# The narrowest diagonal score units take all 512 queries, and the row pieces beside them shrink from 28 to 22 a quad

## The diff under test

The units whose diagonal block is the last of its chunk (keys 384 to 511 of the chunk; two in a quad) form scores and U for all 512 queries; W, its mask, its square and its sum with the values stay at 128 queries, now at columns 384 to 511 of the slot. U's sum over the keys covers the 512 queries, so the row pieces leave those key blocks out: 16 pieces of one part, 4 of two parts of 256 and 2 of four parts of 128 a quad, where there were 16 of one part, 8 of 384 + 128 and 4 of 256 + 256. ScalarE and VectorE take these two units head by head instead of in pairs of heads. Outside the first three quads and the last, VectorE has 15 pieces a quad (19 before) and ScalarE 7 (9 before). The lists that place the pieces, the squares and the experts' turns in the units are drawn up anew.

```diff
@@ -56,40 +56,43 @@
     NS = len(STEPS)
     LOW = [max(0, P * j - HALF * c) for c, j in STEPS]
     DIAG = [P * j >= HALF * c for c, j in STEPS]
-    NARROW = [2 * (HALF - lo) <= HALF for lo in LOW]
+    WIDE = (3,)
+    FROM = [0 if DIAG[k] and lo // P in WIDE else lo for k, lo in enumerate(LOW)]
+    NARROW = [2 * (HALF - at) <= HALF for at in FROM]
     ENDS = [max(k for k in range(NS) if STEPS[k][0] == c) for c in range(CH)]
     ALL = NQ * NS
     MASKS = [0]
     for n in range(ALL):
         MASKS.append(MASKS[-1] + DIAG[n % NS])
 
-    BY_HEAD, MCOLS = [[] for _ in range(4)], TB - 1
-    for g in range(4):
-        short = []
-        for n in range(TB - 1):
-            k, w = P * (n + 1), T - P * (n + 1)
-            if w < HALF:
-                short.append((g, n, k, w, n))
-                continue
-            BY_HEAD[g].append([(g, n, k, HALF, n)])
-            if w > HALF:
-                short.append((g, n, k + HALF, w - HALF, TB - 1 + n))
-        while short:
-            a = short.pop(0)
-            fits = [b for b in short if a[3] + b[3] == HALF]
-            short.remove(fits[0])
-            BY_HEAD[g].append([a, fits[0]])
-    ONE_PART = "1212112112212112211122221111"
-    of_row = [[piece for g in (r, r + 2) for piece in BY_HEAD[g]] for r in range(2)]
-    of_parts = {(r, k): [piece for piece in of_row[r] if (len(piece) == 1) == (k == "1")] for r in range(2) for k in "12"}
-    PIECES = [of_parts[m % 2, k].pop(0) for m, k in enumerate(ONE_PART)]
-    MCOLS += (TB - 1) // 2
+    last_block = [m for m in range(CH * 2) if m not in WIDE][-1]
+    KINDS = "1122111144111122111111"
+    of_kind = {}
+    for r in range(2):
+        singles = [(g, t, HALF, HALF, TB + t) for g in (r, r + 2) for t in range(TB // CH)]
+        rest = [(g, c * TB // CH + m, P * (c * TB // CH + m + 1), P * (last_block - m), c * TB // CH + m)
+                for g in (r, r + 2) for c in range(CH) for m in range(last_block)]
+        rest.sort(key=lambda part: -part[3])
+        of_kind[r, "1"] = [[part] for part in singles]
+        for some in ("2", "4"):
+            of_kind[r, some] = []
+        while rest:
+            group, room = [], HALF
+            for part in list(rest):
+                if part[3] <= room:
+                    group.append(part)
+                    rest.remove(part)
+                    room -= part[3]
+            assert not room
+            of_kind[r, str(len(group))].append(group)
+    PIECES = [of_kind[m % 2, k].pop(0) for m, k in enumerate(KINDS)]
+    assert not any(of_kind.values())
+    MCOLS = TB + TB // CH
     NP = len(PIECES)
-    assert NP == sum(len(pieces) for pieces in BY_HEAD)
-
-    PLAN = ["AV", "AV", "VVAV", "AVVA", "V", "AV", "VV", "V", "V", "AV", "VVVA", "AVV"]
-    PLAN_EARLY = ["VV", "VV", "VAVV", "VVVA", "V", "VA", "VV", "V", "V", "VV", "VVVA", "VVA"]
-    PLAN_LATE = ["AV", "AV", "VVVA", "AVVA", "V", "VA", "AV", "V", "V", "VV", "VAVA", "VVA"]
+
+    PLAN = ["VA", "", "AVVV", "V", "V", "AV", "V", "VA", "V", "AV", "VAAV", "VV"]
+    PLAN_EARLY = ["", "VAV", "AVV", "V", "V", "AVV", "", "V", "AV", "VV", "VVA", "VVV"]
+    PLAN_LATE = ["", "", "VVAV", "V", "V", "VA", "", "AV", "VA", "AV", "VVAA", "VVVV"]
     EARLY, LATE = 3 * NS, ALL - NS
     plan = lambda n: (PLAN_EARLY if n < EARLY else PLAN if n < LATE else PLAN_LATE)[n % NS]
     PIECE_AT, PIECE_COUNT = [[] for _ in range(ALL)], [{"V": 0, "A": 0}]
@@ -99,12 +102,12 @@
             PIECE_COUNT.append({k: v + (k == e) for k, v in PIECE_COUNT[-1].items()})
     assert len(PIECE_COUNT) - 1 == NP * NQ
     PIECE_ENGINE = [e for of_n in PIECE_AT for _, e in of_n]
-    HEADS = [(1, 0, 3, 2) if (PIECE_AT[n][-1][0] % 2 == 0) else (0, 1, 2, 3) for n in range(ALL)]
+    HEADS = [(1, 0, 3, 2) if PIECE_AT[n] and (PIECE_AT[n][-1][0] % 2 == 0) else (0, 1, 2, 3) for n in range(ALL)]
     SCATTERS = TOPK * NT
     PER_STEP = 2
-    POOL_SQUARES = [(0, 1), (0,), (0,), (0, 1), (0, 1), (1,), (1,), (0,), (0,), (0,), (0,), (0, 1)]
-    POOL_EARLY = [(), (), (), (), (1,), (1,), (), (), (), (), (), ()]
-    POOL_LATE = [(0,), (0,), (1,), (0, 1), (0, 1), (0,), (1,), (), (0,), (0,), (1,), (1,)]
+    POOL_SQUARES = [(1,), (0, 1), (0,), (0,), (0, 1), (1,), (1,), (0,), (0,), (0,), (0, 1), (0, 1)]
+    POOL_EARLY = [(), (), (), (0,), (1,), (1,), (), (), (), (), (0,), ()]
+    POOL_LATE = [(0,), (0,), (1,), (0,), (0, 1), (0,), (1,), (1,), (1,), (0,), (0,), (1,)]
     by_pool = lambda n, p: p in (POOL_EARLY if n * PER_STEP < SCATTERS else POOL_SQUARES if n < LATE else POOL_LATE)[n % NS]
     NU, AVLAG = 4, 2
 
@@ -116,8 +119,8 @@
     for p in range(NPAIR):
         TURNS += [("tx", p)] + [("m", i) for i in tiles_of(p)] + [("ga", p), ("gb", p), ("my", p)]
     FFN_FROM, FFN_TO = SCATTERS // PER_STEP + 3, ALL - 15
     FFN_AT, STEP_OF, left = [[] for _ in range(ALL + AVLAG + 2)], {}, list(TURNS)
     for n in range(FFN_FROM, FFN_TO):
         for _ in range((n not in WITHOUT) + (n in TWICE)):
@@ -127,7 +130,7 @@
 
 
     ROWS, BACK_AT, due = -1, [[] for _ in range(ALL)], []
-    ROOM = [0, 0, 2, 1, 1, 0, 2, 0, 2, 1, 0, 1]
+    ROOM = [0, 0, 1, 1, 1, 0, 2, 0, 3, 1, 0, 1]
     for n in range(ALL):
         due += [(p, m) for kind, p in FFN_AT[n - 1] if n and kind == "my" for m in [ROWS, *range(2 * len(tiles_of(p)))]]
         while due and len(BACK_AT[n]) < (ROOM[n % NS] if n < FFN_TO - 2 else 2):
@@ -371,14 +374,14 @@
         bank_of = lambda *who: bank[PLACE[who] % NBANK // 2][:, PLACE[who] % NBANK % 2, :]
         def score(n, k):
 
-            w = HALF - LOW[n % NS]
+            w = HALF - FROM[n % NS]
             if not NARROW[n % NS]:
                 return bank_of("score", 4 * n + k)[:, 0:w]
             return bank_of("score", 4 * n + k % 2)[:, k // 2 * (HALF // 2):k // 2 * (HALF // 2) + w]
 
         def score_pair(n, r):
 
-            return bank_of("score", 4 * n + r).rearrange("p (g t) -> p g t", g=2)[:, :, 0:HALF - LOW[n % NS]]
+            return bank_of("score", 4 * n + r).rearrange("p (g t) -> p g t", g=2)[:, :, 0:HALF - FROM[n % NS]]
 
         piece = lambda m: bank_of("piece", m)
         acc = bank[3][:, 1, :]
@@ -409,10 +412,8 @@
             by_n = msum[:, :, :, :].rearrange("p (b q) g n -> p n b (q g)", b=B)
             bs = slice(b, b + 1)
             for n in range(TB):
-                if n == TB - 1:
-                    engine.memset(to[:, :, :, n], 0.0).then_inc(m_row, 1)
-                elif TB - 1 + n < MCOLS:
-                    engine.tensor_tensor(to[:, :, :, n], by_n[:, n, bs, :], by_n[:, TB - 1 + n, bs, :], ALU.add).then_inc(m_row, 1)
+                if n < TB // CH:
+                    engine.tensor_tensor(to[:, :, :, n], by_n[:, n, bs, :], by_n[:, TB + n, bs, :], ALU.add).then_inc(m_row, 1)
                 else:
                     engine.tensor_copy(to[:, :, :, n], by_n[:, n, bs, :]).then_inc(m_row, 1)
 
@@ -676,10 +677,10 @@
                         rows_of_pair(p)
                     else:
                         give_back(p, m)
-                slot, w = W[n % NU], HALF - LOW[n % NS]
+                slot, lo, w = W[n % NU], LOW[n % NS] - FROM[n % NS], HALF - FROM[n % NS]
                 if DIAG[n % NS] and n < ALL - 1:
                     pool.wait_ge(w_done, 4 * (n + 1))
-                    pool.affine_select(out=slot[:, :, 0:P], in_=slot[:, :, 0:P], compare_op=ALU.is_ge, fill=0.0, base=0,
+                    pool.affine_select(out=slot[:, :, lo:lo + P], in_=slot[:, :, lo:lo + P], compare_op=ALU.is_ge, fill=0.0, base=0,
                                        pattern=[[0, 4], [1, P]], channel_multiplier=-1).then_inc(w_mask, 1)
                 for p in range(2):
                     if by_pool(n, p):
@@ -689,7 +690,7 @@
                             pool.wait_ge(w_mask, MASKS[n + 1])
                         else:
                             pool.wait_ge(w_done, 4 * n + 2 * p + 2)
-                        some = slot[:, 2 * p:2 * p + 2, 0:w]
+                        some = slot[:, 2 * p:2 * p + 2, lo:w]
                         pool.tensor_tensor(some, some, some, ALU.mult).then_inc(r_ready[n % NU], 1)
                 if n >= BIAS_FROM and (n - BIAS_FROM) % 2 == 0 and (n - BIAS_FROM) // 2 < B:
                     x_and_bias((n - BIAS_FROM) // 2)
@@ -865,7 +866,7 @@
                             act.wait_ge(w_mask, MASKS[y + 1])
                         else:
                             act.wait_ge(w_done, 4 * y + 2 * p + 2)
-                        some = W[y % NU][:, 2 * p:2 * p + 2, 0:HALF - LOW[y % NS]]
+                        some = W[y % NU][:, 2 * p:2 * p + 2, LOW[y % NS] - FROM[y % NS]:HALF - FROM[y % NS]]
                         act.activation(some, some, ACT.Square).then_inc(r_ready[y % NU], 1)
 
             act.wait_ge(sums_in, 16 * (2 * NE + 2 + 4))
@@ -990,12 +991,13 @@
 
 
             def average(n, p, of_u):
-                q, (c, j), lo = n // NS, STEPS[n % NS], LOW[n % NS]
+                q, (c, j), at = n // NS, STEPS[n % NS], FROM[n % NS]
```

(19 more changed lines are left out.)

## The program it belongs to

```python
s = jnp.einsum('bhtd,bhsd->bhts', q, k)
s = s - s.mean(axis=-1, keepdims=True)
mad = jnp.abs(s).mean(axis=-1, keepdims=True) + 1e-06
s = s / mad * score_gain
causal = jnp.tril(jnp.ones((T, T), dtype=bool))
s = jnp.where(causal[None, None], s, jnp.asarray(-1000.0, s.dtype))
r = jnp.maximum(s, 0.0) ** POWER                      # POWER = 4
att = r / (r.sum(axis=-1, keepdims=True) + 1e-06)
y = jnp.einsum('bhts,bhsd->bhtd', att, v)
```

## Where the time went without the edit

| | before |
|---|---|
| time, median of 3 | 774.3 us (772.63 to 775.49) |
| the profiled execution's own time | 773.55 us, span 771.7 us |
| mean granted TensorE clock | 0.967 of full speed |
| TensorE matmuls, busy | 708.1 us (92%) |
| VectorE, busy | 672.6 us (87%) |
| ScalarE, busy | 632.4 us (82%) |
| GpSimd, busy | 586.0 us (76%) |
| the chain of work that ended last | TensorE 49%, GpSimd 17%, ScalarE 13%, VectorE 12%, issue 7% |

### Profiler output for the unedited kernel

How to read it: one execution, slowest core, us unless ns; L and a number is a source line. 1 busy time by engine, 2 the same in 40 slices (tenths; PEclk the granted TensorE clock), 3 DMA queues, 4 the chain that set the end, 5 groups by cost and what they waited for, 6 DMA issues and landing times.

```text
span 771.7 us, 23559 instructions
## 1 busy us (share of the span) xinstructions
PE 708.1 (92%) x8661; PEld 310.8 (40%) x8661; DVE 672.6 (87%) x1962; ACT 632.4 (82%) x1374; POOL 586.0 (76%) x594
## 2 busy tenths in 40 slices
PE   7988888788999999999999989999999999998885
PEld 6632221223444344444445334443434444442225
DVE  7668998989889898999888998889989898899982
ACT  3777998989888887888888978889888888788970
POOL 4004887876989889697878988788978979789880
PEclk8996998999999999999999999999999999999998
DMA  9876123166335433232534434052254623321388
GB/s 259 286 214 231 39 61 72 51 168 176 75 85 176 131 107 87 83 130 54 157 103 121 139 97 128 22 159 102 48 120 134 162 82 111 110 58 28 82 110 172
DMA packets 58371, 91.22 MB, mean 118 GB/s; under 512 B 8960, under 2 KB 41344, under 8 KB 58256
## 3 DMA queue, kind: packets, MB, share of 16 engines
q1 hardware_dynamic: 43200, 75.21, 34.6%
q0 software_dynamic: 10784, 12.53, 7.2%
q10 hardware_dynamic: 4272, 1.98, 0.9%
HBM read 61.29 MB, written 28.06 MB: 116 GB/s over the span
## 4 chain that ended last, share of the span: by engine, by line
PE 49%; POOL 17%; ACT 13%; DVE 12%; issue 7%; DMA 2%; DVEq 0%; ACTq 0%; SPq 0%; POOLq 0%
PE bank L996 19%; PE bank L1007 13%; POOL W L693 8%; DVE W L1349 8%; ACT U L848 6%; PE bank L1079 5%; PE bank L1088 4%; POOL W L682 3%; POOL sorted_x L632 3%; PE bank L920 3%; ACT W L869 2%; DVE junk_V L1341 2%; POOL weighted_y L657 2%; ACT junk_A L840 2%; PE bank L1034 1%
## 5 line engine op out<-in xcount | busy, mean ns | idle before, releaser
L1349 DVE SCALAR_TENSOR_TENSOR W<-bank,U 128x512 f32<-128x512 f32 (+1 forms) x512 | 300.7, 650 | 22.8 <-ACT U L848 20.4
L693 POOL TENSOR_TENSOR W<-W 128x1024 f32<-128x1024 f32 (+3 forms) x216 | 303.8, 1420 | 18.2 <-DVE W L1349 7.8
L996 PE MATMUL bank<-W,VS 128*10 128x512 f32 (+3 forms) x1536 | 292.6, 500 | 20.6 <-POOL W L693 9.9
L996 PE MATMUL bank<-U,usel 128*10 128x512 f32 (+3 forms) x1536 | 287.9, 499 | 0.0
L848 ACT ACTIVATE U<-bank 128x512 f32<-128x512 f32 (+1 forms) x512 | 251.6, 594 | 26.4 <-PE bank L1088 26.3
L1341 DVE TENSOR_SCALAR_CACHE_REDUCE junk_V<-bank 128x128 bf16<-128x128 f32 (+3 forms) x493 | 220.5, 493 | 36.6 <-PE bank L1079 34.2
L869 ACT ACTIVATE W<-W 128x1024 f32<-128x1024 f32 (+3 forms) x168 | 148.9, 911 | 9.3 <-POOL W L682 8.1
L1088 PE MATMUL bank<-QS,KS 48*128 48x512 bf16 (+3 forms) x768 | 134.5, 330 | 10.7 <-DVE W L1349 8.8
L682 POOL TENSOR_SCALAR_AFFINE_SELECT W<-W 128x512 f32<-128x512 f32 x127 | 81.6, 643 | 68.4 <-DVE W L1349 41.7
L840 ACT ACTIVATE junk_A<-bank 128x512 bf16<-128x512 f32 (+2 forms) x147 | 82.4, 564 | 43.5 <-PE bank L1079 40.8
L996 PEld LDWEIGHTS bank<-U,usel 128*10 128x10 f32 x1536 | 67.2, 92 | 84.4 <-issue 78.0
(11 more groups left out here) (166 smaller groups left out, 648.2 us busy)
## 6 DMA issues: line engine op xcount, KB each, us to landing
wb<-in_experts SPq DMA_DIRECT2D x39, 707.0 KB, 5.7
qk_parts<-parts SPq DMA_DIRECT2D x8, 768.0 KB, 6.0
KS<-qk_parts SPq DMA_DIRECT2D x192, 32.0 KB
QS<-qk_parts SPq DMA_DIRECT2D x192, 32.0 KB
xt_all<-sorted_x SPq DMA_DIRECT2D x39, 130.0 KB, 5.9
sorted_x<-xt_all SPq DMA_DIRECT2D x3, 1300.0 KB, 12.5
xn_row<-weighted_y POOLq DMA_DIRECT2D x6, 512.0 KB, 6.5
v_stationary<-vb SPq DMA_DIRECT2D x4, 640.0 KB, 4.9
```

What stands on the lines that cost most here:

```text
L693: pool.tensor_tensor(some, some, some, ALU.mult).then_inc(r_ready[n % NU], 1)
L996: last = pe.matmul(acc[32 * g:32 * g + VW, lo:HALF], usel[:, :] if of_u else VS[q % 2][:, j, :, g], (U if of_u else W)[n % NU][:, g, 0:HAL ...
L1349: vec.scalar_tensor_tensor(W[n % NU][:, g, 0:w], score(n, k), 0.0, U[n % NU][:, g, 0:w], ALU.max, ALU.mult).then_inc(w_done, 1)
```

## Forecast, written ahead of the run

TensorE was taken to bound the stretch with experts, VectorE the rest. Of 22 us added, some 15 fall in that stretch; half absorbed leaves 7 to 8, the end gives back 1: 774.3 + 7 = 781 us, between 762 and 795.

## Timing with the edit

The kernel now needs 1.5% more time.

| | before | changed |
|---|---|---|
| time, median of 4 | 773.46 us (771.69 to 775.49) | 784.93 us (784.36 to 785.44) |
| span of the profiled execution | 771.7 us | 782.4 us |
| mean granted TensorE clock | 0.967 | 0.978 |

The ratio is 1.015 (1.0133 to 1.0167): 11.5 us slower.

What follows compares the result with a forecast made beforehand.

Steps and rivals of the forecast that it cites:

- Slower, some 781 us: Whole kernel: predicted 781 us from 774.3 us, between 762 and 795, with chance 0.43 of slower.
- What is added is U's sum on TensorE: TensorE, widened units: 8 matmuls a quad go from 128 to 512 columns, 1.37 us a quad, 22 us in 16.
- ScalarE's longer eviction: ScalarE, widened units: four times 0.613 us in place of two times 0.385, 3.4 us a quad more.
- Scores and pieces cancel: TensorE, each quad: 3,072 columns of pieces given up, 3,072 of scores taken on; pieces' saving of 20 us spent on scores.
- The end of the loop, where VectorE is fullest: Stretch without experts, VectorE busy 48.02 of 50 us: claimed to give back 1 us.
- The rival, that VectorE sets the pace and its relief brings 760 us: VectorE frees banks late, stalling TensorE; about a third of 16 x 2.8 = 45 us comes off; faster had chance 0.36.

## Review

### Why the direction held and the account behind it did not

**The main cause.** The change trades six row pieces a quad for two units of full width, and the pieces with their new lists earned nothing that could pay for the widening: with the 22 pieces and the new lists but units as narrow as before the kernel took 775.0 us (ratio to before 1.0019, 1.0004 to 1.0034). In the profiled executions it gained 2.5 us in the ten middle quads (the 5th to the 14th of 16, which fill the stretch with experts) and lost 2.1 us before and 2.6 us behind them. Widening the units then costs 10 us, to 784.9 us. Of these, some 3.5 us come from handling the two units head by head with four banks (778.5 us with every width still narrow), 1.5 us, not told apart from nothing, from wider scores (780.0 us), and 5 us from U, evicted by ScalarE and summed by TensorE over 512 queries. The split is rough: by the ratios to before (1.0019, 1.0073, 1.0108 and 1.015) the three steps are 4, 3 and 3 us, and only the intervals of the first step lie clearly apart.

**Slower, some 781 us.** The prediction said 7 us slower; 11.5 were measured (784.9 for 773.5 us). Direction and rough size held. That the size did is in part luck, as the next paragraph shows.

**"What is added is U's sum on TensorE", 22 us of busy time, 15 of them in the stretch with experts and half of those taken up by idle time and shorter waits.** This was the step that failed. The count of its matmuls and their price are both off, and the errors nearly cancel. Each matmul of this sum leaves two records in the trace (1,536 records for 4 heads in 192 units, 768 matmuls), so the 8 matmuls a quad are 16 records, and at the prices that were used, which are for one record, they come to 44 us, not 22. And the price of the wide ones was too high: 256 more records of 512 columns added 35.4 us (189.3 to 224.7), 0.14 us each in place of 0.246, and the whole sum grew by 16 us (287.9 to 304.1). All TensorE was 4.8 us busier (708.1 to 712.9 us). In the ten quads it was 8.7 us busier, and idle time took up not half of that but 0.9 us (14.2 to 13.3).

Nor does this busy time turn into time by itself. Alone in the kernel before the wider sum changed nothing in the total (773.55 us, ratio 1.0003, 0.9986 to 1.0019), and narrowing it alone in the changed kernel gained nothing (787.4 us). In the ten middle quads it is a cost, 5.2 us when added to the kernel before (445.8 to 451.1 us). Before that stretch the run with the added sum was 4.5 us ahead of the kernel before, with a granted clock of 0.94 for 0.87 between 60 and 190 us. The Trainium skill, "TensorE: Matmul & The Clock Gate", section "What's actually happening", says that the default state is throttled and that activity releases the throttle; these two rows agree, 0.94 with the added matmuls and 0.87 without. That the clock made the 4.5 us is argued, not shown by a run that holds the clock fixed. What speaks for it is that 33 executions of the kernel before go the same way: the eight with a mean clock of at most 0.962 took 774.0 us at the median, the 14 with 0.969 or more 772.4.

**ScalarE's longer eviction was named and put at nothing in the sum.** It is as much a limit as TensorE's sum. In the ten quads the changed kernel took 453.5 us, 453.8 with the sum narrowed, 454.2 with the eviction narrowed, and 448.0 with both. Whichever stays wide holds the stretch: with the sum narrowed TensorE idles 20.9 us in place of 13.3, with the eviction narrowed it is busy for 442 of 454 us. A sum of terms by engine cannot give this; the loss is nearer to the larger of the two than to their sum. Put alone into the kernel before, where the heads of these units go in pairs, the longer eviction made it 26 us slower (799.2 us) while ScalarE was busy for only 87% of the ten quads: the experts' matmuls waited for VectorE's product of the pairs (6.0 us before the group that waited longest, none there before), which reads the banks that the longer eviction holds. The prediction priced an engine by its busy share; here how long a unit held its banks seems to have counted. That is read from the waits, and no run gave the loop more banks.

**"Scores and pieces cancel" on TensorE.** By columns they do (3,072 each way a quad), by busy time they did not: the scores' group grew by 3 us and the pieces' shrank by 16. It made little difference, since most of the TensorE time that the pieces gave up turned into idle time: with the 22 pieces and narrow units TensorE was 6.4 us less busy in the ten quads and idle for 18.1 us in place of 14.2.

**"The end of the loop, where VectorE is fullest", gives back 1 us.** It lost 1 us in the profiled executions: the last two quads took 74.5 us for 73.3. There ScalarE took VectorE's place, 47.64 of 50 us busy where VectorE had been 48.02.

**The rival, that VectorE sets the pace and its relief brings 760 us, falls.** With the 22 pieces and narrow units VectorE had 27 us less work in the ten quads and they became 2.5 us shorter. Giving VectorE three pieces a quad from ScalarE's in the changed kernel left it at 785.6 us.

**Open.** The new lists of squares and experts' turns, put into the kernel before with its old pieces, cost 6 us (778.8 us). So the 22 pieces with lists of their own are worth nothing, but whether pieces that gain are paired with lists that lose was not separated: no run has the new pieces with the old lists. Nor were the four banks separated from the instructions by head.

### What to carry to other kernels

Where several engines are 85 to 97% busy in a loop with few buffers, work taken off one of them may earn nothing, and work added to either of two may cost the same as work added to both; take back each part alone and both together before a cause is named. Removed work is to be valued by a run that removes it alone, not by its busy time. And when a buffer is shared in turn, ask of each longer instruction what it holds back, not only how full its engine is.

### What the runs showed of the hardware

Added matmuls cost nothing in the total here: with 8 x 384 more float32 columns a quad the mean granted clock from 60 to 190 us was 0.94 for 0.87, and the fourth quad ended at 229.8 us for 234.3. The means are made of spells between the two levels, 0.50 (1.2 GHz) and 1.00 (2.4 GHz): in slices of 5 us from 75 to 190 us the kernel before was under full clock in eight of 23, down to 0.54, and the run with the added columns in one.

The amount of matmul work is not all that sets this clock. With the pieces cut and the units narrow it was 0.84 there, and the stretch ended at 236.4 us. But with the new lists alone, and every matmul kept, it was 0.84 too; the changed kernel had 0.93, and 0.87 when only ScalarE's eviction was narrowed. Nor does a higher clock alone end that stretch sooner: the changed kernel, at 0.93, ended it at 236.4 us.
